# A bitonic sort's change of direction, moved from VectorE's multiply into TensorE's turn

**Trace summary.** One profiled execution on the slowest core, in us unless ns is written; L12 is line 12 of the kernel. 1 busy time (PEld: TensorE's weight loads), 2 busy tenths in 40 slices (PEclk: granted clock), 3 DMA queues, 4 the chain that ended last, 5 costly groups with the idle time before them and its releaser, 6 DMA issues. The chain is left out here.

```text
span 3430.4 us, 45468 instructions
## 1 busy us (share of the span) xinstructions
PE 2004.9 (58%) x8022; PEld 1190.8 (35%) x8023; DVE 2566.5 (75%) x6016; ACT 160.3 (5%) x434; POOL 1867.1 (54%) x1934
## 2 busy tenths in 40 slices
PE   1221113655666555566666666555566245999999
PEld 1211111222332222232332323222233124888887
DVE  9999988777888777778887887777777454555554
ACT  0000002000000000000000000000000000100000
POOL 1420058777777777777777777777772753300000
PEclk6555555887888777778778787777777667999999
DMA  2100021111111111111111111111110117845544
GB/s 95 42 0 0 0 62 36 30 30 30 31 34 31 31 31 31 31 32 31 31 31 31 31 33 31 32 31 31 31 24 11 28 20 183 236 199 236 236 183 195
DMA packets 114059, 212.14 MB, mean 62 GB/s; under 512 B 67255, under 2 KB 70443, under 8 KB 101223
## 3 DMA queue, kind: packets, MB, share of 16 engines
q0 software_dynamic: 61184, 64.57, 11.2%
q1 hardware_dynamic: 38480, 123.94, 9.3%
q10 hardware_dynamic: 14096, 20.85, 1.8%
HBM read 94.66 MB, written 113.17 MB: 61 GB/s over the span
## 5 line engine op out<-in xcount | busy, mean ns | idle before, releaser
L1426 POOL DMA_INDIRECT layer_fetched<-table,graph_rows_now x1766 | 1708.4, 967 | 591.9 <-issue 538.0
L1505 PE MATMUL layer_ps_sum<-layer_onehot,layer_fetched 128*65 128x256 f32 (+1 forms) x3584 | 1175.9, 437 | 283.9 <-DVE layer_onehot L1670 222.4
L1670 DVE SCALAR_TENSOR_TENSOR layer_onehot<-layer_ps_weights,layer_places_now,layer_weights_now 128x256 f32<-128x256 f32 (+1 forms) x1792 | 825.6, 463 | 35.2 <-issue 34.1
L1658 DVE TENSOR_TENSOR graph_acc<-graph_acc,layer_ps_sum 65x256 f32 (+1 forms) x1792 | 716.5, 400 | 50.7 <-PE layer_ps_sum L1505 29.6
L1505 PEld LDWEIGHTS layer_ps_sum<-layer_onehot,layer_fetched 128*65 128x65 f32 x3584 | 436.7, 153 | 899.7 <-DVE layer_onehot L1670 849.1
L1902 DVE TENSOR_TENSOR dense_results<-dense_ps,dense_fc_b 128x500 f32<-128x500 f32 x400 | 271.1, 678 | 250.5 <-PE dense_ps L1957 250.5
L1957 PE MATMUL dense_ps<-dense_w_high,dense_x_low 128*128 128x500 f32 x800 | 312.1, 390 | 0.0
L1957 PE MATMUL dense_ps<-dense_w_high,dense_x_high 128*128 128x500 f32 x800 | 311.3, 389 | 0.0
L1957 PE MATMUL dense_ps<-dense_w_low,dense_x_high 128*128 128x500 f32 x800 | 311.2, 389 | 0.0
L1484 PE MATMUL layer_ps_scores<-all_ident,layer_fetched 128*64 128x128 f32 (+1 forms) x112 | 29.5, 414 | 350.8 <-DMA layer_fetched<-table,graph_rows_now 350.8
L1581 DVE TENSOR_TENSOR layer_own_loop<-layer_ps_scores,graph_marks 64x256 f32<-64x256 f32 (+1 forms) x30 | 11.9, 398 | 260.8 <-PE layer_ps_scores L1484 260.8
(11 more groups left out here) (335 smaller groups left out, 1875.0 us busy)
## 6 DMA issues: line engine op xcount, KB each, us to landing
out<-dense_results SPq DMA_DIRECT2D x80, 1250.0 KB, 4.4
layer_fetched<-table SPq DMA_DIRECT2D x3328, 0.3 KB
layer_fetched<-table,graph_rows_now POOLq DMA_INDIRECT x1766, 2.4
dense_raw<-in_L_rec_fc_w ACTq DMA_DIRECT2D x4, 2500.0 KB, 12.6
dense_fc_b<-in_L_rec_fc_b ACTq DMA_DIRECT2D x5, 1250.0 KB, 13.9
table<-sort_table SPq DMA_DIRECT2D x1, 3369.1 KB
sort_nodes<-in_L_rec_service_emb SPq DMA_DIRECT2D x1, 3125.0 KB
sort_table<-in_L_rec_service_emb SPq DMA_DIRECT2D x1, 3125.0 KB
```

Source lines behind the costliest of these rows:

```text
L1426: nc.gpsimd.indirect_dma_start(fetched[:, r, :], None, table, bass.IndirectOffsetOnAxis(ap=rows_now[:, r:r + 1], axis=0)).then_inc(landed[ ...
L1505: nc.tensor.matmul(ps_sum[r % SLOTS][0:LOADS, 0:heads * P], fetched[:, half * rows + r, 0:LOADS], onehot[:, r % SLOTS].rearrange("p h c -> ...
L1658: v.tensor_tensor(to, to, ps_sum[q % SLOTS][0:LOADS, 0:heads * P].rearrange("p (h c) -> p h c", h=heads), ALU.add).then_inc(added, 1)
L1670: v.scalar_tensor_tensor(out=onehot[:, r % SLOTS, :, :], in0=lane_close.unsqueeze(1).to_broadcast([P, heads, P]), scalar=places_now[:, r:r ...
```

**Old kernel.**

| what | value |
|---|---|
| time, median of 3 runs | 3435.15 us (3433.34 to 3437.59) |
| the profiled execution | 3432.21 us, its span 3430.4 us |
| busy share of the span: PE, DVE, ACT, POOL | 58%, 75%, 5%, 54% |
| 176 to 456 us, the stages over partitions: DVE busy | 267.36 us of 280 |
| the same stretch: PE busy, granted clock | 48.21 us, 0.55 |
| multiplies by the signs (L540), 28 in all | 480 ns each |
| turns of the keys (L393), 224 in all | 418 and 383 ns mean |

**Computes.**

```python
g = gat_conv(service_emb, src, dst, W1, att_src1, att_dst1, b1, heads=2)
g = jax.nn.elu(g)
g = gat_conv(g, src, dst, W2, att_src2, att_dst2, b2, heads=1)
ctx = g[context_idx].reshape(B, -1)
x = jnp.concatenate([user_emb[user_idx], ctx], axis=1)
return x @ fc_w + fc_b
```

**Modification.** GpSimd makes seven diagonal matrices from the identity and the sign columns. The turn of the keys becomes a float32 product of the keys with the stage's signed diagonal, in place of a transpose with the identity, and the multiplies go. The exchange at distance 1 that ends a stage is done in two halves of 1024 columns, each of which releases two banks to TensorE. The turn back stays a transpose.

```diff
+        signs = m.sbuf("signs", [P, PART_BITS, P])
...
+            pool.wait_ge(turn_ready, 1)
+            for n in range(PART_BITS):
+                g.tensor_scalar(signs[:, n, :], ident[:, :], turn[:, n + 1:n + 2], None, ALU.mult).then_inc(signs_ready, 1)
...
+            pe.wait_ge(signs_ready, PART_BITS)
             for n in range(PART_BITS):
...
                             if way == 0:
-                                out, inp = turned[:, c * P:(c + 1) * P], key_a[:, c * P:(c + 1) * P]
+                                of = key_a if n else key_b
+                                last = nc.tensor.matmul(turned[:, cols], of[:, cols], signs[:, n, :],
+                                                        start=True, stop=True)
                             else:
-                                out, inp = turned[:, c * P:(c + 1) * P], key_b[:, c * P:(c + 1) * P]
-                            last = nc.tensor.transpose(out, inp, ident[:, :])
+                                last = nc.tensor.transpose(turned[:, cols], key_b[:, cols], ident[:, :])
...
+            def exchange_halves(to, of, dist):
+
+                for h in range(2):
+                    cols = bank(h, COLS // 2)
+                    a = pairs(of[:, cols], dist)
+                    compare(pairs(to[:, cols], dist), a[LOW], a[HIGH], LOW, HIGH).then_inc(before_turn, banks // 2)
...
-                    for b in range(banks):
-                        v.tensor_scalar(key_a[:, bank(b)], at[:, bank(b)], turn[:, n:n + 1], None, ALU.mult
-                                        ).then_inc(before_turn, 1)
...
+                    elif j or n == PART_BITS:
+                        exchange(to, at, 1 << j)
                     else:
-                        exchange(to, at, 1 << j)
+                        exchange_halves(to, at, 1 << j)
```

More of the change, by code:

```diff
@@ L187, in weights_and_sort @@
         step = m.sem("step")
+        turn_ready = m.sem("turn_ready")
+        signs_ready = m.sem("signs_ready")
         before_turn = m.sem("before_turn")
@@ L388, in _ @@
                         for c in range(b * BANK // P, (b + 1) * BANK // P):
+                            cols = slice(c * P, (c + 1) * P)
                             if way == 0:
-                                out, inp = turned[:, c * P:(c + 1) * P], key_a[:, c * P:(c + 1) * P]
-                            else:
-                                out, inp = turned[:, c * P:(c + 1) * P], key_b[:, c * P:(c + 1) * P]
-                            last = nc.tensor.transpose(out, inp, ident[:, :])
+                                of = key_a if n else key_b
+                                last = nc.tensor.matmul(turned[:, cols], of[:, cols], signs[:, n, :],
+                                                        start=True, stop=True)
+                            else:
+                                last = nc.tensor.transpose(turned[:, cols], key_b[:, cols], ident[:, :])
                         last.then_inc(after_turn, 1)
@@ L448, in _ @@
             mine.then(v.tensor_copy(turn[:, PART_BITS:PART_BITS + 1], sign[:, PART_BITS - 1:PART_BITS]))
+            dve.sem_inc(turn_ready, 1)
             def join_loops(keys):
@@ L537, in _ @@
                 else:
-                    for b in range(banks):
-                        v.tensor_scalar(key_a[:, bank(b)], at[:, bank(b)], turn[:, n:n + 1], None, ALU.mult
-                                        ).then_inc(before_turn, 1)
+                    assert at is (key_a if n > 1 else key_b)
                     of = turned
```

**Forecast.** The prediction took VectorE, busy nearly without a gap, to set the sort, and nothing after to start before the sorted keys. Seven changes times 1.5 us saved is 10.5 us: 3424.5 us, 8 times in 10 between 3419 and 3431 us.

**After the run.** Run time stayed within half a per cent, up by 0.16%.

The kernel after takes 3441.63 us (median of 20 runs, 3436.76 to 3444.22), the kernel before 3435.7 us in the same comparison (20 runs, 3429.26 to 3438.88). The ratio is 1.0016, with a 95% interval of 1.0010 to 1.0023: slower by about 6 us, where 11 us of gain were forecast.

What follows compares the result with a forecast made beforehand.

Steps and rivals of the forecast that it cites:

- what the change takes off VectorE's path: Each direction change in the sort: first compare at about 322.5 instead of 324.07 us, 1.5 to 1.6 us saved.
- what the sort loses, the end loses: Sort to kernel end: what a direction change costs VectorE reaches the end in full, seven times.
- that a product runs like a turn: TensorE's turns in the sort: product 0.24 us, turn 0.23 us, taken as equal, at most 0.1 us of longer weight load.
- who sets the pace of the banks: Behind the first compare of a direction change: banks follow at the pace of ScalarE and VectorE, and that stays.
- The way it could fail: Sort's turns: products at twice 0.23 us add 3.7 us a change, 2.2 beyond the saving; about 3450 us; slower given 0.07.
- the signed diagonals: GpSimd's making of the diagonals for the sort: done long before they are needed; no cost given.

**Why the prediction was wrong.**

**The main cause.** The turn of a 128x128 tile as a float32 product keeps TensorE busy for twice the time of the turn as a transpose, at the same clock. In the trace a product is two records, each with its own weight load; a transpose is one. At 1.2 GHz a bank of four takes 1.71 us in place of 0.85 us, and VectorE waits for the banks. With turns replaced by products and nothing else changed, the kernel before went from 3434.4 to 3448.3 us. In nine copies of one stage, run one after another in one execution, a stage took 7.81 us with VectorE's multiplies and turns, 6.21 us with the multiplies gone and the exchange in halves but turns kept, and 8.76 us when those turns became products (means of three). So 1.59 us were gained and 2.55 us lost.

**Right: what the change takes off VectorE's path.** The prediction said that TensorE would start 1.3 us after the last exchange's start, and that the first compare would come 1.5 to 1.6 us earlier if a product ran like a turn. TensorE started after 1.35 us, four half pieces took 2.5 us as forecast, and the copies of the stage with halves and turns are 1.59 us shorter than those with multiplies.

**Right, within what can be measured: what the sort loses, the end loses.** The sort's last instruction starts 5.2 us later, at 465.43 instead of 460.24 us, and the median rose by 5.9 us. With the products alone it started 17.1 us later and the median rose by 14.0 us; with products and the last exchange whole again these were 14.8 and 10.2 us. In all four traces VectorE's first one-hot of the first layer follows 131.5 to 131.8 us behind that instruction, so the sort's delay arrives there in full; why less of it reached the end in the two experiments no run shows.

**Wrong: that a product runs like a turn.** The prediction divided 3.68 us by sixteen turns (0.23 us each) and 1.91 us by eight plain float32 products of layer 1's end (0.24 us each), and took the two as equal. The second division was wrong: these eight records, at the end of the first layer, are four products (two blocks of nodes by two heads, with 65 rows each and not 128 as in the sort), so a product took 0.48 us, twice a turn. The count could have been had from the page of before:

```profile
L1505 PE MATMUL layer_ps_sum<-layer_onehot,layer_fetched 128*65 128x256 f32 (+1 forms) x3584 | 1175.9, 437 | 283.9 <-DVE layer_onehot L1670 222.4
L1670 DVE SCALAR_TENSOR_TENSOR layer_onehot<-layer_ps_weights,layer_places_now,layer_weights_now 128x256 f32<-128x256 f32 (+1 forms) x1792 | 825.6, 463 | 35.2 <-issue 34.1
```

The loop makes one one-hot and one float32 product per tile of edges: 1792 one-hots, 3584 product records. The duration of a record is no help, since records overlap: at the low clock a product's record lasts 421 ns and a turn's 421 ns too, though turns followed each other every 0.21 us (a bank of four in 0.85 us). The kernel after shows the pace: sixteen products leave 32 records, and at the low clock a bank of four takes 1.71 us, from one copy to the next, where a bank of four turns took 0.85 us.

**Wrong as well: who sets the pace of the banks.** The prediction said that behind the first compare the banks follow at the pace of ScalarE and VectorE. But TensorE set it already. In the kernel before, ScalarE's copy of the second bank waits 0.48 us for the turns, and VectorE compares that bank as soon as it is copied:

```profile
324.41 0.41 DVE L469 TENSOR_TENSOR sort_key_b<-sort_turned,sort_upper 128x256 f32<-128x256 f32 x1
324.51 0.37 ACT L331 COPY sort_upper<-sort_turned 128x256 f32<-128x256 f32 x1 [0.48 <-PE sort_turned L393]
324.92 0.42 DVE L468 TENSOR_TENSOR sort_key_b<-sort_turned,sort_upper 128x256 f32<-128x256 f32 x1
```

The 0.85 us between two banks is thus the time of four turns at 1.2 GHz. VectorE alone is faster: in stage n = 6 of the kernel before, where the granted clock rose during the last turns (0.50 up to 367.60 us, 1.00 from 368.00 us on), it starts on the fourth bank 0.67 us after the third:

```profile
368.27 0.42 DVE L468 TENSOR_TENSOR sort_key_a<-sort_turned,sort_upper 128x256 f32<-128x256 f32 x1
368.61 0.41 DVE L469 TENSOR_TENSOR sort_key_a<-sort_turned,sort_upper 128x256 f32<-128x256 f32 x1
368.94 0.41 DVE L468 TENSOR_TENSOR sort_key_a<-sort_turned,sort_upper 128x256 f32<-128x256 f32 x1
```

So there was nothing to hide a slower turn behind, and what a bank of products takes longer at 1.2 GHz, 0.86 us, reached VectorE in full.

**The way it could fail was named, and priced too high.** The prediction said that products at twice a turn's time would lose 2.2 us net a change and end near 3450 us. The factor of two was right; the net loss was 0.66 us a stage (4.6 us over seven). Most of the difference is the granted clock: with four banks at 1.71 instead of 0.85 us, 3.4 us, less the 1.59 us gained, a stage would have lost 1.8 us (an estimate for the low clock throughout). Three stretches of the stage shown from the kernel after, inside its products (columns: start:end, length, busy time and count of PE, PEld, DVE, ACT and POOL, granted clock, DMA share, GB/s):

```profile
324.00:326.00 2.00, 1.96 (x9) 1.96 (x10) 1.19 (x2) 0.00 (x0) 0.00 (x0) 0.50 0.00 0
326.00:327.80 1.80, 1.80 (x10) 1.80 (x10) 0.76 (x2) 0.37 (x1) 0.00 (x0) 0.50 0.00 0
328.60:329.70 1.10, 1.10 (x11) 0.94 (x9) 0.84 (x4) 0.37 (x1) 0.00 (x0) 1.00 0.00 0
```

The products start at 1.2 GHz (0.50) and end at 2.4 GHz (1.00), where a bank takes 0.89 us (copies at 328.88 and 329.77 us), nearly the 0.85 us of a bank of turns at 1.2 GHz. How early the clock rises differs from stage to stage, and with it the stage: mean clock and length of stages n = 2, 4 and 6 after, in the same view:

```profile
208.73:217.63 8.90, 6.32 (x32) 6.13 (x32) 5.52 (x12) 1.49 (x4) 0.00 (x0) 0.63 0.00 0
...
282.56:290.44 7.88, 5.30 (x32) 5.11 (x32) 5.52 (x13) 1.49 (x4) 0.00 (x0) 0.72 0.00 0
...
365.62:374.58 8.96, 6.38 (x32) 6.19 (x32) 5.52 (x12) 1.49 (x4) 0.00 (x0) 0.63 0.01 2
```

VectorE's work is the same 5.52 us in all three; what is left is its wait for products.

The Trainium skill ("TensorE: Matmul & The Clock Gate", Terms) gives transpose mode as four times faster for float32; this case's trace has a factor of two, 1.71 against 0.85 us a bank at the same clock. The Trainium skill ("FP8 and Floating Point Precision", TensorE Precision Notes) says that a true float32 product takes four passes through the array; the trace shows two records and two weight loads for each product, and no run here shows what passes within a record.

**Too light: the signed diagonals.** They were ready long before they were needed, as the prediction said. But making them took GpSimd 9.4 us, in which VectorE's exchanges took 2.19 us instead of 2.10 us; with a slightly later start this cost 0.5 us. The diagonals are the cause: with products by the plain identity, and so no diagonals to make, the same exchanges took 2.10 us; with the diagonals kept and the last exchange whole again they took 2.19 us once more. What it is in GpSimd's work that slows VectorE no run shows.

**What stays open.** The part behind the sort varied by 9 us between traces, and nothing here says what sets it. What a sort with the signs at a turn's price would take, no run shows: the copies of the stage with halves and turns leave the signs out, and a whole sort without them would put the keys in another order. By these copies it would save 7 x 1.59 = 11 us (an estimate). Why a product takes twice a turn's time is not shown beyond the two records and the two weight loads.

**What to carry to other kernels.**

Before a transpose is turned into a float32 product to save an elementwise pass, price the product by the pace of a stream whose number of products is known from the code, not by records: here one product was two records. An engine with idle time can still set the pace of a hand-over that goes bank by bank: TensorE was busy 48 of 280 us, yet ScalarE's copies waited 0.48 us for each further bank already before the change, and VectorE 0.95 us once a bank took 1.71 us. So read inside the hand-over who waits for whom. Taking the multiplies away and releasing by halves was worth 1.59 us a stage by itself, and one change can hide such a gain behind a larger loss.

**What the runs showed of the hardware.**

- A 128x128 float32 product leaves two records of TensorE and two of its weight load; a float32 transpose of the same size leaves one of each. In a stream at 1.2 GHz that is 1.71 us for four products against 0.85 us for four transposes.
- The products were granted the higher clock before they were through. In the copies of the stage with halves, sixteen turns took 3.54 to 3.68 us, nearly or wholly at 0.50; sixteen products took 6.14 to 6.23 us, streamed without a gap, and in the third of their four banks the granted clock went from 0.50 to 1.00. Turns raise it too, but mostly too late to gain by it: in stage n = 6 of the kernel before it was 0.50 up to 367.60 us, inside the sixteen turns, and 1.00 from 368.00 us on, where the last of them ran. So a doubled load cost 2.55 us a stage and not the 3.4 us that four banks at 0.86 us more would make (an estimate).
- Seven GpSimd multiplies of 128x128 float32 took 9.4 us together, and the VectorE exchanges beside them took 4% longer (2.19 against 2.10 us) in all three kernels that make the diagonals, and not in the two that make none.
